# A layer of attention and feed-forward on one core: down's high products alone between z, u and scores, its float16 low products in one run before up

## The chip, the cores and the metric

The kernel runs on one core of a Trainium2 chip. The metric is the device time of one execution in microseconds (us), taken as the median of several executions. The profile shows one further execution with a record of nearly every instruction.

## The reference: what is computed

The input x has 8 sequences of 512 tokens with 256 features, all in float32. Each sequence goes through one block of local attention and one gated feed-forward with weights rounded to -1, 0 and 1:

```python
# x: (8, 512, 256); windows of W = 128 tokens, each sees itself and the window before
q, k, v = jnp.split(layernorm(x) @ w_attn.T, 3, axis=-1)
sim = jnp.where(keep, (q / W) @ k2.T, 0.0)       # per window of 128 queries, 256 keys
x = x + (jnp.square(relu(sim)) @ v2) @ w_o.T
# feed-forward, hidden width 704, weights quantised to -1, 0, 1
y = layernorm(x)
hidden = sigmoid(y @ quantize(w1).T) * (y @ quantize(w2).T)
x = x + hidden @ quantize(w3).T
```

## The kernel before

**Stages.** For each sequence `b` the kernel computes z = M·xᵀ (`z_products`, M is w_q and w_k multiplied together once), u = x·(w_v w_o) (`u_products`), the scores (`scores`), the attention sum (`attend`), the first feed-forward products (`up`, for w1 and w2) and the second one (`down`, for w3). TensorE (PE) computes all of them, and every one is split into a high and a low part so that float32 accuracy is kept: `x = hi + lo`, where hi is rounded to the PE's float32r form. After each product ScalarE (ACT) copies the PSUM bank out as the high part (`z_hi`, `u_hi`, `hid_hi`), and then VectorE (DVE) subtracts this from the same bank to get the low part (`z_lo`, `u_lo`). For the hidden layer GpSimd (POOL) makes the low part (`hid_lo`, in float16). The ternary weights need no low part, so `up` and `down` have a float32r product (high) and a float16 product (low) of each block: `w3T`/`hid_hi` and `w3T_16`/`hid_lo`.

**Banks.** `z`, `u`, `scores` and `attend` share the two banks `a_bank[0]` and `a_bank[1]`, each in halves h = 0 and 1. A product may only write a half when the stage before has been read out of it. `a_take` writes this as `pe.wait_ge(a_drained, turn - 1 + h)`. So the first half of u waits for the first `z_lo` of DVE, the second for the second, and scores waits for the two `u_lo` in the same way. `down` accumulates in `d_bank[0]` (tokens 0 to 255) and `d_bank[1]` (the rest).

**Chunks.** The hidden width of 704 makes six chunks (`NU` = 6): five of 128 rows (`HC` = 5) and a tail of 64. `up(b, n)` computes chunk n: two banks (w1 and w2) by two blocks of K, high and low, which is 8 matmuls of 512 columns, and 4 for the tail. `down(b, n)` adds chunk n to the output: 4 matmuls of 256 columns for high and 4 for low. The tail's high and low parts are stacked in one operand (`tail_st`), so that it has only 4, all float32r.

**Order.** All orders are written out by hand. The kernel is a pipeline over three sequences: step `a` (a = 2 to 7, of which 3 to 6 are a loop on the engines) runs z, u, scores and attend of sequence a, up of sequence f = a - 1 and down of sequence g = a - 2. On PE a step is z, down 0 and 1, u, down 2 and 3, scores, down 4 and 5, up 0 and 1, attend, up 2 to 5. On DVE a step begins with `z_low(a)`, then `stats_ahead(a + 1)`, `u_low(a)`, `norm1(a + 1)`, `x2_low_landed(f)`, `mask(a, ...)`; it ends with `hidden(f, 4)`, `turn2(a)`, which is a transposition of 128 by 1024 elements, and `hidden(f, 5)`. The instructions of one engine run in their written order.

**Lines in the profile.** L339 is the helper `three` (z, u, scores, attend), L423 `up`, L443 `down`. On DVE L773 is a low part from a bank, L781 the transposition, L870 `hidden`. On ACT L577 is a high part from a bank, L618 the gate, L628 `hid_hi`. L1051 is `hid_lo` on POOL.

Of the kernel before, what the change touches and what calls it, by code (L numbers as in the profile page):

```python
# [23 lines left out]
P = 128  # L24
# [21 lines left out]
def turn_of(b, stage, last):  # L46

    if isinstance(b, int) and (b, stage) in FIRST_TURNS:
        return FIRST_TURNS[b, stage]
    return b * 8 + {ZT: 6, UV: 8, SC: 10, YA: 12, X2T: 14}[stage]  # L50
# [9 lines left out]
def build(nc, x, w_attn, w_o, w1, w2, w3, out):  # L60
    B, T, D = x.shape
    H = w1.shape[0]
    NB = T // P
    KD = D // P
    HC = H // P
# [4 lines left out]
    NU = HC + 1  # L70
# [6 lines left out]
    with ExitStack() as ctx:  # L77
        def sb(name, shape, dt=F32):
            return ctx.enter_context(nc.sbuf_tensor(name, shape, dt))

        def bank(name):
            return ctx.enter_context(nc.psum_tensor(name, [P, 512], F32))

        def sem(name):
            return ctx.enter_context(nc.semaphore(name))
# [13 lines left out]
        w12T = sb("w12T", [P, KD, NCH, P], F32R)  # L99
        w3T = sb("w3T", [P, HC + 1, D], F32R)  # L100
        w12T_16, w3T_16 = sb("w12T_16", [P, KD, NCH, P], F16), sb("w3T_16", [P, HC, D], F16)
# [19 lines left out]
        x2T_hi, x2T_lo = sb("x2T_hi", [P, KD, T], F32R), sb("x2T_lo", [P, KD, T], F32R)  # L121
        x2T_lo16 = sb("x2T_lo16", [P, KD, T], F16)
# [7 lines left out]
        hid_hi, hid_lo = sb("hid_hi", [P, HC, T], F32R), sb("hid_lo", [P, HC, T], F16)  # L130
        tail_hi = sb("tail_hi", [TAIL, T], F32R)
        tail_st = sb("tail_st", [P, T], F32R)
# [4 lines left out]
        d_bank = [bank("d_bank0"), bank("d_bank1")]  # L137
# [24 lines left out]
        hid_hi_ready, hid_lo_ready, hid_lo_last = sem("hid_hi_ready"), sem("hid_lo_ready"), sem("hid_lo_last")  # L162
        d_full, out_ready = sem("d_full"), sem("out_ready")
# [138 lines left out]
        def _(pe):  # L302
# [40 lines left out]
            def z_products(b):  # L343

                x_hi, x_lo = xT_of(b)
                if not (isinstance(b, int) and b < 2):

                    pe.wait_ge(x_lo_ready, (b - 1) * KD)
                for m in range(KD):
                    bk = a_take(b, ZT, m, need=XT if isinstance(b, int) and b < 2 else None)  # L350
                    ms = slice(m * P, (m + 1) * P)
                    three(bk[:, :], [(m_hi[:, k, ms], m_lo[:, k, ms], x_hi[:, k, :], x_lo[:, k, :])
                                     for k in range(KD)]).then_inc(a_full, 1)

            def u_products(b):
                x_hi, x_lo = xT_of(b)
                for h in range(2):
                    bk = a_take(b, UV, h)
                    for j in (2 * h, 2 * h + 1):
                        js = slice(j * P, (j + 1) * P)  # L360
                        last = three(bk[:, (j % 2) * D:(j % 2 + 1) * D],
                                     [(x_hi[:, k, js], x_lo[:, k, js], wvo_hi[:, k, :], wvo_lo[:, k, :])
                                      for k in range(KD)])
                    last.then_inc(a_full, 1)

            def scores(b):
                x_hi, x_lo = xT_of(b)


                for h, parts in enumerate(([(0, 0, 0), (1, P, 2 * P)], [(3, 2 * P, 0), (2, 2 * P, 2 * P)])):  # L370
                    bk = a_take(b, SC, h, need=ZT)
                    for j, q0, c0 in parts:
                        js, qs = slice(j * P, (j + 1) * P), slice(q0, q0 + 2 * P)
                        last = three(bk[:, c0:c0 + 2 * P],
                                     [(x_hi[:, k, js], x_lo[:, k, js], z_hi[:, k, qs], z_lo[:, k, qs])
                                      for k in range(KD)])
                    last.then_inc(a_full, 1)
# [18 lines left out]
            def up(b, n):  # L396

                if isinstance(b, int) and b == 0 and n in (0, 1):

                    pe.wait_ge(prep_drained, len(FILLS12) - (n == 0))  # L400
                if n == 0:

                    if isinstance(b, int) and b in (0, B - 1):
                        pe.wait_ge(a_drained, turn_of(b, X2T, B - 1) + 2)
                    else:
                        pe.wait_ge(x2_lo_ready, b * KD)
                    if not (isinstance(b, int) and b == 0):
                        pe.wait_ge(w12_copied, len(COPIES12))
                again = not (isinstance(b, int) and b == 0 and n < 2)
                if again:  # L410
                    if n == 1:
                        pe.wait_ge(hid_ready, b * NU)
                    else:
                        pe.wait_ge(gate_ready, b * NU + n - 1)
                chunks = [n, HC + n] if n < HC else [2 * HC]
                first = isinstance(b, int) and b == 0
                for w, part, lows in ((w12T, x2T_hi, 0), (w12T, x2T_lo, 1) if first else (w12T_16, x2T_lo16, 1)):
                    for g, c in enumerate(chunks):
                        if again and lows == 0 and g == 1 and n != 1:

                            pe.wait_ge(hid_ready, b * NU + n - 1)
                        for k in range(KD):
                            last = pe.matmul(up_bank[n % 2][g][:, :], w[:, k, c, :], part[:, k, :],  # L423
                                             start=(lows == 0 and k == 0), stop=(lows == 1 and k == KD - 1))
                last.then_inc(up_full, 1)

            def down(b, n, tokens=range(NB)):

                if isinstance(b, int) and b == B - 1 and n >= NU - 2:

                    pe.wait_ge(hid_lo_last, n - (NU - 2) + 1)
                else:
                    pe.wait_ge(hid_lo_ready, b * NU + n + 1)
                if n == HC:

                    pe.wait_ge(hid_hi_ready, b * (NU + 1) + NU + 1)
                parts = [(hid_hi[:, n, :], w3T), (hid_lo[:, n, :], w3T_16)] if n < HC else [(tail_st[:, :], w3T)]
                for q, (part, w) in enumerate(parts):
                    for j in tokens:
                        if n == 0 and q == 0 and j % 2 == 0 and not (isinstance(b, int) and b == 0):  # L440

                            pe.wait_ge(out_ready, b * 2 + j // 2 - 1)
                        last = pe.matmul(d_bank[j // 2][:, (j % 2) * D:(j % 2 + 1) * D], part[:, j * P:(j + 1) * P],  # L443
                                         w[:, n, :], start=(n == 0 and j % 2 == 0 and q == 0),
                                         stop=(n == NU - 1 and q == len(parts) - 1), skip_group_check=True)
                        if n == NU - 1 and j % 2 == 1:
                            last.then_inc(d_full, 1)

            def turn_ternary(ns):

                for n in ns:
                    before = [m for m in range(n) if FILL_BANKS[m] is FILL_BANKS[n]]
                    if before:

                        pe.wait_ge(prep_drained, before[-1] + 1)
                    for q, (hi, lo) in enumerate(ternary_blocks(n)):
                        o = FILL_BANKS[n][:, q * P:(q + 1) * P]
                        pe.matmul(o, hi, ident_bf[:, :], start=True, stop=False)
                        last = pe.matmul(o, lo, nident_bf[:, :], start=False, stop=True)
                    last.then_inc(prep_full, 1)  # L460
# [24 lines left out]
            for e in range(KD):  # L485
                for c in range(KD):
                    last = pe.transpose(d_bank[1][:, e * D + c * P:e * D + (c + 1) * P], wo_n[:, c, e * P:(e + 1) * P],
                                        ident[:, :])
# [44 lines left out]
            def step(a):  # L533

                f, g = a - 1, a - 2
                z_products(a)
                down(g, 0)
                down(g, 1)
                u_products(a)
                down(g, 2)  # L540
                down(g, 3)
                scores(a)
                down(g, 4)
                down(g, 5)
                up(f, 0)
                up(f, 1)
                attend(a)
                for n in (2, 3, 4, 5):
                    up(f, n)

            first_step()
            step(2)
            with pe.Fori(3, B - 1) as i:
                step(i)
            step(B - 1)
            last = B - 1
# [614 lines left out]
```

## Time and profile before

| | |
|---|---|
| time, median of 3 runs | 243.9 us (243.7 to 245.59) |
| the profiled execution | 245.93 us, of which the span from the first to the last instruction is 244.1 us |
| PE busy | 231.4 us, 95% of the span |
| DVE busy | 192.5 us, 79% |
| ACT busy | 126.8 us, 52% |
| POOL busy | 121.7 us, 50% |
| mean granted TensorE clock | 0.983 of full speed |

An engine is busy while one of its instructions is open. PE's matmuls overlap, since the next one starts while the last still drains, so a busy PE says little by itself: the distance from one start to the next is what a matmul costs.

### The profile page before, as it was taken

The numbers are of one execution on the slowest core, as the hardware profiler recorded it, in microseconds if no ns is written. First come the engines' busy times: TensorE is split into PE (matmuls) and PEld (weight loads), VectorE is DVE, ScalarE is ACT, GpSimd is POOL, SyncE is SP. The second block draws the span as 40 slices with busy tenths as digits, with TensorE's granted clock in tenths as the row PEclk, the third lists the DMA queues.
The fourth block names the chain that finished last, engine by engine and source line by source line (L and its number), as shares of the span: only waits on it lengthen the run. The fifth ranks groups of instructions, "written<-read, shape, count | busy, mean of one in ns | idle before, by whom it ended". The sixth has DMA issues, their size and how long they took to land.

```text
span 244.1 us, 4583 instructions
## 1 busy us (share of the span) xinstructions
PE 231.4 (95%) x1498; PEld 188.4 (77%) x1498; DVE 192.5 (79%) x388; ACT 126.8 (52%) x226; POOL 121.7 (50%) x141
## 2 busy tenths in 40 slices
PE   7899999992899999999999999999999999999994
PEld 7689798871798769975897689777987699759573
DVE  3489988699779888988988988998898865574453
ACT  2276837724245473556456555457454737446461
POOL 2620864938633673266443764367226722576250
PEclk9999999997699999999999999999999999999998
DMA  7965520012210604051302303050306040200202
GB/s 221 342 221 175 166 93 3 1 22 66 50 39 0 175 1 86 3 134 38 69 17 58 114 12 74 7 165 0 86 0 172 0 89 0 84 6 1 86 3 86
DMA packets 18222, 18.08 MB, mean 74 GB/s; under 512 B 1184, under 2 KB 17952, under 8 KB 18208
## 3 DMA queue, kind: packets, MB, share of 16 engines
q1 hardware_dynamic: 17392, 17.11, 25.3%
q10 hardware_dynamic: 816, 0.79, 0.9%
q8 instruction: 8, 0.13, 0.2%
q14 instruction: 6, 0.05, 0.1%
HBM read 7.41 MB, written 4.19 MB: 48 GB/s over the span
## 4 chain that ended last, share of the span: by engine, by line
PE 83%; DVE 6%; POOL 3%; issue 3%; DMA 2%; ACT 2%; SPq 0%; DVEq 0%; POOLq 0%
PE a_bank L339 33%; PE up L423 29%; PE d_bank L443 17%; DMA wat<-in_L_attn_w_attn_dram 2%; PE d_bank L466 2%; DVE xn L767 1%; POOL rstd L1036 1%; DVE z_lo L773 1%; DVE above L910 1%; DVE below L910 1%; POOL at_lo L1058 1%; POOL w3T L1098 1%; DVE hid L870 1%; POOL hid_lo L1051 1%; ACT x2T_hi L577 0%
## 5 line engine op out<-in xcount | busy, mean ns | idle before, releaser
L1051 POOL TENSOR_TENSOR hid_lo<-hid,hid_hi 128x512 f16<-128x512 f32 x39 | 52.2, 1347 | 35.1 <-ACT hid_hi L628 34.9
L423 PE MATMUL up<-x2T_hi,w12T 128*128 128x512 f32 x176 | 54.4, 426 | 0.7 <-ACT w12T L642 0.6
L870 DVE TENSOR_TENSOR hid<-up,gate 128x512 f32<-128x512 f32 (+1 forms) x48 | 32.6, 679 | 19.1 <-ACT gate L618 13.2
L423 PE MATMUL up<-x2T_lo,w12T 128*128 128x512 f16 (+1 forms) x176 | 46.6, 383 | 0.0
L618 ACT ACTIVATE gate<-up 128x512 f32<-128x512 f32 x40 | 23.9, 596 | 30.7 <-PE up L423 30.7
L423 PEld LDWEIGHTS up<-x2T_hi,w12T 128*128 128x128 f32 x176 | 31.8, 189 | 9.3 <-ACT w12T L642 0.8
L1058 POOL TENSOR_TENSOR at_lo<-sc_sq,at_hi 128x512 fp32r<-128x512 f32 (+1 forms) x16 | 19.2, 1226 | 33.1 <-ACT at_hi L610 33.0
L767 DVE TENSOR_SCALAR xn<-xs,mv,rstd 128x256 f32<-128x256 f32 (+1 forms) x64 | 30.4, 526 | 2.4 <-POOL rstd L1036 1.9
L628 ACT ACTIVATE hid_hi<-hid 128x512 fp32r<-128x512 f32 x40 | 25.1, 628 | 13.7 <-DVE hid L870 13.2
L423 PEld LDWEIGHTS up<-x2T_lo,w12T 128*128 128x128 f16 (+1 forms) x176 | 15.8, 109 | 20.5 <-issue 11.3
L443 PE MATMUL d_bank<-w3T,hid_hi 128*128 128x256 f32 x160 | 27.8, 294 | 0.0
L755 DVE BATCH_NORM_STATS2 stats<-xs 128x6 f32<-128x256 f32 (+1 forms) x64 | 23.3, 413 | 4.3 <-DMA xs<-in_L_attn_x_dram 3.1
L443 PE MATMUL d_bank<-w3T,hid_lo 128*128 128x256 f16 x160 | 24.8, 275 | 0.0
L781 DVE STREAM_TRANSPOSE turned<-xn 128x1024 f32<-128x1024 f32 x12 | 24.5, 2039 | 0.1
L443 PEld LDWEIGHTS d_bank<-w3T,hid_hi 128*128 128x128 f32 x160 | 22.3, 189 | 1.1
L577 ACT ACTIVATE u_hi<-a_bank 128x512 fp32r<-128x512 f32 x16 | 9.6, 597 | 25.3 <-PE a_bank L339 25.3
L1033 POOL TENSOR_SCALAR veps<-mv 128x2 f32<-128x2 f32 (+1 forms) x25 | 4.9, 194 | 33.4 <-DVE mv L761 32.4
L1036 POOL TENSOR_TENSOR rstd<-veps,neg_half 128x2 f32<-128x2 f32 (+1 forms) x25 | 20.4, 817 | 2.1
L339 PE MATMUL a_bank<-xT_hi,m_hi 128*128 128x512 f32 x28 | 12.8, 458 | 5.6 <-issue 5.6
L609 ACT ACTIVATE sc_sq<-sc_pos 128x512 f32<-128x512 f32 (+1 forms) x16 | 9.2, 572 | 16.4 <-DVE sc_pos L835 16.2
L339 PE MATMUL a_bank<-u_hi,at_hi 128*128 128x256 f32 x56 | 17.2, 308 | 0.4 <-DVE z_lo L773 0.4
L773 DVE TENSOR_TENSOR u_lo<-a_bank,u_hi 128x512 fp32r<-128x512 f32 x16 | 10.9, 689 | 8.3 <-ACT u_hi L577 8.3
(131 smaller groups left out, 536.8 us busy)
## 6 DMA issues: line engine op xcount, KB each, us to landing
xs<-in_L_attn_x_dram SPq DMA_DIRECT2D x7, 512.0 KB, 3.4
out_dram<-xs SPq DMA_DIRECT2D x7, 512.0 KB, 3.2
wat<-turned SPq DMA_DIRECT2D x24, 128.0 KB, 2.7
w_n<-turned SPq DMA_DIRECT2D x24, 128.0 KB, 2.7
w_n<-in_L_ffn_w_dram SPq DMA_DIRECT2D x2, 640.0 KB, 6.0
w_n<-in_L_ffn_w_dram SPq DMA_DIRECT2D x1, 704.0 KB, 8.0
wat<-in_L_attn_w_attn_dram SPq DMA_DIRECT2D x1, 512.0 KB, 5.8
out_dram<-xs SPq DMA_DIRECT2D x2, 256.0 KB, 2.1
```

What stands on the lines that cost most here:

```text
L339: last = pe.matmul(out_ap, l, r, start=(at == 0), stop=(at == n - 1))
L423: last = pe.matmul(up_bank[n % 2][g][:, :], w[:, k, c, :], part[:, k, :], start=(lows == 0 and k == 0), stop=(lows == 1 and k == KD - 1))
L443: last = pe.matmul(d_bank[j // 2][:, (j % 2) * D:(j % 2 + 1) * D], part[:, j * P:(j + 1) * P], w[:, n, :], start=(n == 0 and j % 2 == 0 an ...
L618: g = act.activation(gate[:, n % 2, :], up_bank[n % 2][0][:, :], ACT.Sigmoid, scale=1.0 / FFN_UP)
L628: act.activation(hid_hi[:, n, :], hid[:, n % 2, :], ACT.Copy).then_inc(hid_hi_ready, 1)
L755: dve.bn_stats(stats[:, j, :], xblk(b, j)).then_inc(stats_done, 1)
L767: dve.tensor_scalar(xn[:, j, :], xblk(b, j), mv[:, j, 0:1], rstd[:, j:j + 1], ALU.subtract, ALU.mult).then_inc(xn_ready, 1)
L781: return dve.transpose(dst[:, :].rearrange("p (m g r) -> p m g r", m=4, r=32), src[:, :, :].rearrange("p j (k c m) -> p m (j k) c", c=32, ...
L870: dve.tensor_tensor(hid[rows, n % 2, :], up_bank[n % 2][1 if n < HC else 0][rows, :], gate[rows, n % 2, :], ALU.mult).then_inc(hid_ready, 1)
L1036: pool.tensor_tensor(rstd[:, blocks], veps[:, blocks], neg_half[:, blocks], ALU.pow).then_inc(rstd_ready, 1)
L1051: pool.tensor_tensor(o, i, h.bitcast(F32), ALU.subtract).then_inc(hid_lo_ready, 1)
L1058: pool.tensor_tensor(at_lo[:, h, cols], sc_sq[:, h, cols], at_hi[:, h, cols].bitcast(F32), ALU.subtract).then_inc(at_lo_ready, 1)
```

## The change

It does three things on PE, and nothing on the other engines. First, between z and u, and between u and scores, only the high products of two chunks of down are left (8 matmuls where there were 16), and after scores the high products of chunk 4 and the tail. Second, all low products of the five chunks, 20 matmuls, follow the tail in one run, first those of `d_bank[0]`, then those of `d_bank[1]`. Third, `up` computes the low products of chunks 0, 3 and 5 before the high ones, and those of 1, 2 and 4 after them. The closing part of the kernel, after step 7, keeps the old `down`.

```diff
@@ up @@
-                for w, part, lows in ((w12T, x2T_hi, 0), (w12T, x2T_lo, 1) if first else (w12T_16, x2T_lo16, 1)):
+                halves = [(w12T, x2T_hi), (w12T, x2T_lo) if first else (w12T_16, x2T_lo16)]
+                if n in (0, 3, 5):
+
+                    halves.reverse()
+                for q, (w, part) in enumerate(halves):
                     for g, c in enumerate(chunks):
-                        if again and lows == 0 and g == 1 and n != 1:
+                        if again and q == 0 and g == 1 and n != 1:
 
                             pe.wait_ge(hid_ready, b * NU + n - 1)
                         for k in range(KD):
                             last = pe.matmul(up_bank[n % 2][g][:, :], w[:, k, c, :], part[:, k, :],
-                                             start=(lows == 0 and k == 0), stop=(lows == 1 and k == KD - 1))
+                                             start=(q == 0 and k == 0), stop=(q == 1 and k == KD - 1))
@@ new beside down @@
+            def down_high(b, n):
+
+                pe.wait_ge(hid_hi_ready, b * (NU + 1) + n + 1)
+                for j in range(NB):
+                    if n == 0 and j % 2 == 0 and not (isinstance(b, int) and b == 0):
+
+                        pe.wait_ge(out_ready, b * 2 + j // 2 - 1)
+                    pe.matmul(d_bank[j // 2][:, (j % 2) * D:(j % 2 + 1) * D], hid_hi[:, n, j * P:(j + 1) * P],
+                              w3T[:, n, :], start=(n == 0 and j % 2 == 0), stop=False, skip_group_check=True)
+
+            def down_tail(b):
+
+                pe.wait_ge(hid_lo_ready, b * NU + HC + 1)
+                pe.wait_ge(hid_hi_ready, b * (NU + 1) + NU + 1)
+                for j in range(NB):
+                    pe.matmul(d_bank[j // 2][:, (j % 2) * D:(j % 2 + 1) * D], tail_st[:, j * P:(j + 1) * P],
+                              w3T[:, HC, :], start=False, stop=False, skip_group_check=True)
+
+            def down_lows(b):
+
+                for h in range(2):
+                    for n in range(HC):
+                        if h == 0:
+                            pe.wait_ge(hid_lo_ready, b * NU + n + 1)
+                        for j in (2 * h, 2 * h + 1):
+                            last = pe.matmul(d_bank[h][:, (j % 2) * D:(j % 2 + 1) * D], hid_lo[:, n, j * P:(j + 1) * P],
+                                             w3T_16[:, n, :], start=False, stop=(n == HC - 1), skip_group_check=True)
+                    last.then_inc(d_full, 1)
@@ step @@
                 z_products(a)
-                down(g, 0)
-                down(g, 1)
+                down_high(g, 0)
+                down_high(g, 1)
                 u_products(a)
-                down(g, 2)
-                down(g, 3)
+                down_high(g, 2)
+                down_high(g, 3)
                 scores(a)
-                down(g, 4)
-                down(g, 5)
+                down_high(g, 4)
+                down_tail(g)
+                down_lows(g)
                 up(f, 0)
                 up(f, 1)
                 attend(a)
```

How the instructions move is seen at three places. The first is PE between the last product of z and the first of u, in the loop (steps 3 to 6); `wvo_hi,xT_hi` is the first matmul of u. Before:

```order
L443 MATMUL d_bank<-w3T,hid_hi 128x256 [waits out_ready]
L443 MATMUL d_bank<-w3T,hid_hi 128x256
L443 MATMUL d_bank<-w3T,hid_hi 128x256 [waits out_ready]
L443 MATMUL d_bank<-w3T,hid_hi 128x256
L443 MATMUL d_bank<-w3T,hid_lo 128x256 x4
L433 REGISTER_ALU
L443 MATMUL d_bank<-w3T,hid_hi 128x256 [waits hid_lo_ready]
L443 MATMUL d_bank<-w3T,hid_hi 128x256 x3
L443 MATMUL d_bank<-w3T,hid_lo 128x256 x4
L320 REGISTER_ALU
L339 MATMUL a_bank<-wvo_hi,xT_hi 128x256 [waits a_drained]
```

And now:

```order
L460 MATMUL d_bank<-w3T,hid_hi 128x256 [waits out_ready]
L460 MATMUL d_bank<-w3T,hid_hi 128x256
L460 MATMUL d_bank<-w3T,hid_hi 128x256 [waits out_ready]
L460 MATMUL d_bank<-w3T,hid_hi 128x256
L455 REGISTER_ALU
L460 MATMUL d_bank<-w3T,hid_hi 128x256 [waits hid_hi_ready]
L460 MATMUL d_bank<-w3T,hid_hi 128x256 x3
L320 REGISTER_ALU
L339 MATMUL a_bank<-wvo_hi,xT_hi 128x256 [waits a_drained]
```

Sixteen matmuls stood between the end of z and the wait for `a_drained`, and now there are eight. Between u and scores it is the same.

The second place is PE from the end of scores to attend, in step 2 (not a loop, so that no register instruction stands between). Before:

```order
L443 MATMUL d_bank<-w3T,hid_hi 128x256 x4
L443 MATMUL d_bank<-w3T,hid_lo 128x256 x4
L443 MATMUL d_bank<-w3T,tail_st 128x256 x4
L423 MATMUL up_0<-x2T_hi,w12T 128x512 x2
L423 MATMUL up_1<-x2T_hi,w12T 128x512 x2
L423 MATMUL up_0<-x2T_lo,w12T 128x512 x2
L423 MATMUL up_1<-x2T_lo,w12T 128x512 x2
```

And now:

```order
L460 MATMUL d_bank<-w3T,hid_hi 128x256 x4
L468 MATMUL d_bank<-w3T,tail_st 128x256 x4
L478 MATMUL d_bank<-w3T,hid_lo 128x256 x20
L427 MATMUL up_0<-x2T_lo,w12T 128x512 x2
L427 MATMUL up_1<-x2T_lo,w12T 128x512 x2
L427 MATMUL up_0<-x2T_hi,w12T 128x512 x2
L427 MATMUL up_1<-x2T_hi,w12T 128x512 x2
L427 MATMUL up_0<-x2T_hi,w12T 128x512 x2
```

The sixteen low matmuls of chunks 0 to 3 have come here, and the run of float16 goes on into up.

The third place is the start of that run in the loop, where the waits can be seen. Now:

```order
L468 MATMUL d_bank<-w3T,tail_st 128x256 [waits hid_hi_ready]
L468 MATMUL d_bank<-w3T,tail_st 128x256 x3
L476 REGISTER_ALU
L478 MATMUL d_bank<-w3T,hid_lo 128x256 [waits hid_lo_ready]
L478 MATMUL d_bank<-w3T,hid_lo 128x256
L476 REGISTER_ALU
L478 MATMUL d_bank<-w3T,hid_lo 128x256 [waits hid_lo_ready]
L478 MATMUL d_bank<-w3T,hid_lo 128x256
```

A register instruction and a wait stand before every second float16 matmul, five times; before, each had eight matmuls behind it.

## Rows read from the trace of the kernel before

**Rows 1.** Stretches: us; busy (x) of PE, PEld, DVE, ACT, POOL; clock; DMA share; GB/s.

```profile
38.00:50.00 12.00, 11.72 (x87) 10.29 (x88) 9.10 (x18) 7.80 (x14) 8.68 (x9) 1.00 0.01 2
...
61.70:66.20 4.50, 4.45 (x12) 3.59 (x13) 3.77 (x4) 1.23 (x2) 3.17 (x5) 0.61 0.14 26
...
193.41:219.45 26.04, 26.04 (x171) 21.01 (x170) 16.58 (x31) 13.12 (x25) 12.23 (x13) 1.00 0.16 42
```

**Rows 2.** PE in step 5, from z to u: start us, us, instruction.

```profile
141.34 0.58 PE L339 MATMUL a_bank<-xT_hi,m_hi 128*128 128x512 f32 x1
141.75 0.40 PE L339 MATMUL a_bank<-xT_lo,m_hi 128*128 128x512 f32 x1
...
144.09 0.39 PE L339 MATMUL a_bank<-xT_hi,m_lo 128*128 128x512 f32 x1
144.32 0.64 PE L443 MATMUL d_bank<-w3T,hid_hi 128*128 128x256 f32 x4
144.80 0.61 PE L443 MATMUL d_bank<-w3T,hid_lo 128*128 128x256 f16 x4
145.16 0.72 PE L443 MATMUL d_bank<-w3T,hid_hi 128*128 128x256 f32 x4
145.72 0.61 PE L443 MATMUL d_bank<-w3T,hid_lo 128*128 128x256 f16 x4
146.09 0.37 PE L339 MATMUL a_bank<-wvo_hi,xT_hi 128*128 128x256 f32 x1
146.29 0.28 PE L339 MATMUL a_bank<-wvo_lo,xT_hi 128*128 128x256 f32 x1
```

**Rows 3.** DVE in step 5; in brackets the idle time before.

```profile
141.94 0.69 DVE L870 TENSOR_TENSOR hid<-up,gate 128x512 f32<-128x512 f32 x1 [0.65 <-POOL hid_lo L1051]
142.55 2.03 DVE L781 STREAM_TRANSPOSE turned<-xn 128x1024 f32<-128x1024 f32 x1
144.50 0.64 DVE L870 TENSOR_TENSOR hid<-up,gate 64x512 f32<-64x512 f32 x1
145.07 1.27 DVE L773 TENSOR_TENSOR z_lo<-a_bank,z_hi 128x512 fp32r<-128x512 f32 x2
...
147.81 0.38 DVE L761 BATCH_NORM_AGGREGATE mv<-stats 128x2 f32<-128x6 f32 x4 [0.15 <-DVE stats L755]
148.42 0.69 DVE L773 TENSOR_TENSOR u_lo<-a_bank,u_hi 128x512 fp32r<-128x512 f32 x1 [0.24 <-ACT u_hi L577]
```

**Rows 4.** POOL before the end of step 4, the low part that DVE waits for.

```profile
140.22 1.62 POOL L1051 TENSOR_TENSOR hid_lo<-hid,hid_hi 128x512 f16<-128x512 f32 x1 [0.90 <-ACT hid_hi L628]
```

**Rows 5.** DVE and PE in the opening part, where u waited for z_lo.

```profile
18.18 0.69 DVE L773 TENSOR_TENSOR z_lo<-a_bank,z_hi 128x512 fp32r<-128x512 f32 x1
...
18.93 0.39 PE L339 MATMUL a_bank<-wvo_hi,x2T_hi 128*128 128x256 f32 x1
...
19.15 0.28 PE L339 MATMUL a_bank<-wvo_lo,x2T_hi 128*128 128x256 f32 x1
```

**Rows 6.** PE in up, two float16 blocks of neighbouring chunks.

```profile
137.95 1.04 PE L423 MATMUL up<-x2T_lo,w12T 128*128 128x512 f16 x4
...
139.74 1.04 PE L423 MATMUL up<-x2T_lo,w12T 128*128 128x512 f16 x4
```

**Rows 7.** PE's z in step 3, and DVE's z_lo in steps 3, 7 and 2.

```profile
89.25 0.58 PE L339 MATMUL a_bank<-xT_hi,m_hi 128*128 128x512 f32 x1
...
92.90 1.27 DVE L773 TENSOR_TENSOR z_lo<-a_bank,z_hi 128x512 fp32r<-128x512 f32 x2
...
197.15 1.27 DVE L773 TENSOR_TENSOR z_lo<-a_bank,z_hi 128x512 fp32r<-128x512 f32 x2
...
65.31 0.69 DVE L773 TENSOR_TENSOR z_lo<-a_bank,z_hi 128x512 fp32r<-128x512 f32 x1 [0.54 <-ACT z_hi L577]
```

**Rows 8.** The two longest idle gaps of PE after 26 us.

```profile
38.28 1.20 PE L423 MATMUL up<-x2T_hi,w12T 128*128 128x512 f32 x4 [0.60 <-ACT w12T L642]
...
61.75 0.77 PE L339 MATMUL a_bank<-xT_hi,m_hi 128*128 128x512 f32 x1 [5.57 <-issue]
```

## The prediction

> **What bounds the kernel now.** I read the stretches first. A whole step shows PE busy for all of its 26.04 us at the full clock [rows 1], and z starts in step 3 at 89.25 [rows 7], in step 5 at 141.34 [rows 2] and in step 7 at 193.41 [rows 1]: two steps each in 52.08 and 52.07 us, so 26.04 us a step. Next I read PE's order of time between z and u: every matmul follows the one before at an even distance, with no idle time in brackets [rows 2]. So a step lasts as long as PE's matmuls, and whatever shortens these or makes PE wait counts in full, five or six times. Last I read DVE, since u may write the first half of the bank only after DVE's first `z_lo`. It starts at 145.07, well after z's end at 144.32 [rows 2, 3], and no idle time stands before it: DVE came late because it was busy. That is covered today by sixteen matmuls of down, and this is the place the change touches.
>
> **What the switch between float32r and float16 costs.** Narrow matmuls (256 columns) first. Four float32r take 0.48 us from 144.32 to 144.80, that is 0.119 each. In a float16 block of four, the last starts 0.61 - 0.27 = 0.34 us after the first (0.27 being one matmul's own open time), so 0.11 each. The starts of the two float16 blocks are 145.72 - 144.80 = 0.92 us apart [rows 2], and eight matmuls at these distances make 4 x 0.119 + 4 x 0.109 = 0.91. One change there and back therefore costs 0.01 us, and 0.015 at most. The first float32r after float16 is open for 0.37 instead of 0.28 us [rows 2], but its start is as much earlier, only 0.37 us after that of a block of four; counted by starts, nothing is lost. Wide ones (512 columns): float16 blocks are 139.74 - 137.95 = 1.79 us apart [rows 6]; z's float32r come every (144.09 - 141.75) / 10 = 0.234 us [rows 2], a float16 one every (1.04 - 0.38) / 3 = 0.22 us [rows 6], which makes 1.80 to 1.81 for eight. Here the switch costs nothing.
>
> **What the change removes.** A step has eleven float16 blocks now, five in down and six in up. After it there are four: down's lows with up's chunk 0, chunk 1, chunks 2 and 3, chunks 4 and 5. Seven pairs of switches go, five of them narrow: 5 x 0.015 = 0.07 us a step. Bounds: 0 from below, and 7 x 0.015 = 0.10 from above if the wide ones count as well. Over six steps 0.4 us (0 to 0.6). The closing part has the same down and one or two merged blocks in up: nothing. In step 1 both parts of up are float32r, and the new order changes nothing that another engine sees, since `up_full` comes after both parts anyway.
>
> **What the change adds: a wait before u.** Two blocks of float16 leave the stretch between z and u. Eight high matmuls take 0.95 us from 144.32, so u's first is due at 145.27 and its second at 145.39. It needs the first `z_lo`. The row at 145.07 holds two instructions in 1.27 us; one is open for about 0.67 us, so the first ends at 145.74. What PE does after such a release is seen in the opening part: `z_lo` ends at 18.18 + 0.69 = 18.87, u's first matmul starts at 18.93 and its second only at 19.15 [rows 5], 0.28 us after the release. In step 5 u's second matmul would start at 145.74 + 0.28 = 146.02, against 145.39 due: **0.63 us of waiting**.
>
> Is 145.07 bound to stay? Before `z_lo` DVE has the tail's `hidden`, the transposition of 2.03 us and `hidden(f, 4)`, and this one waited 0.65 us for POOL's `hid_lo` [rows 3], which ran from 140.22 to 141.84 and had itself waited for ACT's `hid_hi` [rows 4]. That chain starts at the end of up's chunk 3 on PE. So DVE is led by PE, and its `z_lo` keeps its distance to z whatever the step's length is: the wait comes back in each step rather than once. The distance is 145.07 - 141.34 = 3.73 us in step 5, 197.15 - 193.41 = 3.74 in step 7, and 92.90 - 89.25 = 3.65 in step 3 [rows 1, 2, 3, 7]. Step 2 is free: its z ran partly at the lower clock and took 4.45 us [rows 1], and `z_lo` ends at 65.31 + 0.69 = 66.0 [rows 7], before u is due at 66.20 + 0.95 = 67.15. So the sum has 0.55 once and 0.63 four times, **3.1 us**. Bounds: without the slow restart (release at 0.06 us, start at once) 0.53 a step, 2.6 us; with the PE work between chunk 3 and z shortened by a switch pair, which brings z but not DVE nearer, 0.65 a step, 3.3 us.
>
> **The second shield, between u and scores.** u would run from 145.80 to about 148.62 and eight high matmuls bring scores' first to 149.57. Its bank half is released by the first `u_lo`: DVE is through with its statistics at 147.81 + 0.38 = 148.19, ACT's `u_hi` comes 0.28 us earlier than now because u does, so `u_lo` starts near 148.2 and ends at 148.9 [rows 3]. That leaves 0.6 us: covered. The second half needs the second `u_lo`, about 1.42 us later, and is due 1.44 us later: covered as well. Down's tail is due at about 152.9, more than a microsecond after its `tail_st`, which POOL takes up once ACT is done with u. The moved lows were finished in the step before, and up comes later than now, so `x2_lo` and `at_lo` gain room. DVE's sum for the first half of sequence g comes a little earlier. I cost all these at nothing.
>
> **The sum.** 3.1 - 0.4 = +2.7 us. The profiled execution would go from a span of 244.1 to 246.8 us, and with the 1.8 us that lie around the span from 245.9 to 248.6; the median of the runs was 2.0 us below that execution, so I forecast 243.9 + 2.7 = **246.6 us**. With the bounds: 243.9 + 2.6 - 0.6 = 245.9 to 243.9 + 3.3 = 247.2.
>
> **Rivals.**
>
> *The shield holds.* If DVE came to `z_lo` 0.63 us earlier, only the saved switches would be left: 243.9 - 0.4 = **243.5 us**, on the faster side though within 1%. It could come so if the wait of 0.65 us for POOL vanished [rows 3]: POOL's `hid_lo` took 1.62 us there, and 1.3 us would release 0.3 of it. Against it: the chain begins with PE and nothing in it is changed. It decides where `z_lo` ends before 145.2. Halfway there the result would be near 245. Chance 0.12.
>
> *The switch is dear.* If the 0.09 us by which the first float32r of a block is longer [rows 2] were a real loss, seven a step would give back 0.63 us, and six steps 3.8 us: 243.9 + 3.1 - 3.8 = **243.2 us**. The starts speak against it. Chance 0.04.
>
> *More waits than one.* The run of lows has a wait and a register instruction before every second float16 matmul, thus every 0.22 us, where now each has eight matmuls behind it. Nothing in the trace shows such a density. If PE's sequencer fell behind by 0.05 to 0.1 us at each of five, a step would get 0.25 to 0.5 us more, and the whole 1.5 to 3: **248.1 to 249.6 us**. The same price would follow if the 0.6 us at scores were lost. Chance 0.13.
>
> *The clock falls.* Five new pauses could lower PE's clock. A gap of 5.57 us before step 2 did so: the stretch after it shows 0.61 of the clock (1.2 instead of 2.4 GHz in part of it), and z took 4.45 instead of 2.98 us [rows 1, 2, 8]. The gap of 0.60 us at 38.28 did not; the stretch around it shows 1.00 [rows 1, 8]. If each of the five cost the 1.5 us of that case, the result would be 246.6 + 7.4 = **254 us**. Chance 0.02. The Trainium skill, page "TensorE: Matmul & The Clock Gate", section "A second HAM failure mode: psum-queue depth-cycling", tells of a kernel in which short pauses between groups of matmuls made the clock go back and forth between its two levels; on this, the gap at 38.28 speaks against it here.
>
> **How the numbers follow.** The forecast has the chance that is left, 0.69. About 1% (2.4 us, so 246.3) is what can be told from no change. The forecast's own range, 245.9 to 247.2, lies on both sides of it, with some two thirds above: 0.46 slower, 0.23 the same. The two dear rivals add 0.15 to slower. The shield (0.12) and the switch (0.04) go to the same, but for 0.02 that I keep for faster. Slower 0.61, same 0.37, faster 0.02. The range leaves out the first two rivals below and the upper half of the third: 245.0 to 248.5.
>
> **What would show it.** In the changed profile, steps 3 to 7 should last 26.6 us from z to z, with PE idle about 0.5 us before u's first matmul, released by DVE's `z_lo`, and step 2 without it. Before scores, the tail and the lows there should be no gap, and the lows should come every 0.109 us. I am wrong if DVE's `z_lo` starts less than 3.3 us after z, if the step without its wait is shorter than 25.9 us, or if gaps stand at the lows.

## The result, and the profile after

| | before | after |
|---|---|---|
| time, median | 243.95 us of 4 runs (243.7 to 245.59) | 247.69 us of 4 runs (246.26 to 248.56) |
| ratio, with its 95% interval | | 1.0114 (1.0073 to 1.0154) |
| the profiled execution | 245.93 us, span 244.1 | 247.01 us, span 245.3 |
| mean granted TensorE clock | 0.983 | 0.985 |

The changed kernel is slower, by 1.1%. The median is 3.7 us above, but the two profiled spans differ by only 1.2 us. Both numbers contain something that is not the change: the opening part, which takes up to 1.8 us more in some executions than in others (last section), and z of step 2, which runs partly at the lower clock. The profiled pair can be split at that z. It starts at 61.75 us before and at 59.87 now, 1.9 us earlier, and takes 4.45 us before and 4.76 now. From its end (66.20 and 64.63) to the end of the span it is 177.9 and 180.7 us. There the loss is 2.8 us, and the steps show where.

The page of the changed kernel shows the same work with more idle time. PE is busy for 230.9 us against 231.4, and DVE for the same 192.5; the group of u's first product carries the wait:

```profile
PE 230.9 (94%) x1498; PEld 190.2 (78%) x1498; DVE 192.5 (78%) x388; ACT 126.6 (52%) x226; POOL 121.8 (50%) x141
...
L339 PE MATMUL a_bank<-wvo_hi,xT_hi 128*128 128x256 f32 x56 | 16.4, 292 | 1.9 <-DVE z_lo L807 1.9
```

The stretches from z to z, steps 2 to 6, and last z of step 2 alone (us; busy (x instructions) of PE, PEld, DVE, ACT, POOL; clock; DMA share; GB/s), against [rows 1]:

```profile
59.87:87.79 27.92, 27.92 (x169) 22.88 (x170) 23.25 (x46) 13.21 (x24) 13.62 (x17) 0.93 0.23 58
87.79:114.31 26.52, 26.21 (x170) 21.43 (x169) 23.34 (x46) 14.19 (x26) 13.31 (x15) 1.00 0.24 60
114.31:140.93 26.62, 26.22 (x170) 21.43 (x169) 23.31 (x46) 14.23 (x26) 13.44 (x15) 1.00 0.23 59
140.93:167.53 26.60, 26.22 (x171) 21.44 (x169) 23.30 (x46) 14.22 (x26) 13.46 (x15) 1.00 0.24 59
167.53:194.15 26.62, 26.22 (x171) 21.43 (x169) 23.30 (x46) 14.16 (x26) 13.44 (x15) 1.00 0.23 59
59.87:64.63 4.76, 4.76 (x12) 3.76 (x13) 3.72 (x4) 1.23 (x2) 3.12 (x5) 0.56 0.20 38
```

Before, PE was busy for all of a step of 26.04 us. Now steps 3 to 6 last 26.52 to 26.62, and PE is idle for 0.3 to 0.4 of them. Step 2 has no idle time; it is 0.4 us longer than before (27.92 against 89.25 - 61.75 = 27.50), and 0.3 of that is its z. The clock stays at 1.00 in steps 3 to 6. The four steps together grew from 104.16 us to 106.36, by 2.2; step 7 has the same wait.

Step 2 of the changed kernel, down's highs and u's first matmul, with no wait between them:

```profile
64.63 1.12 PE L460 MATMUL d_bank<-w3T,hid_hi 128*128 128x256 f32 x8
65.59 0.28 PE L339 MATMUL a_bank<-wvo_hi,xT_hi 128*128 128x256 f32 x1
```

PE in step 5 (start us, us, instruction; in brackets the idle time before, and what ended it), against [rows 2]:

```profile
140.93 0.39 PE L339 MATMUL a_bank<-xT_hi,m_hi 128*128 128x512 f32 x1
...
143.73 1.10 PE L460 MATMUL d_bank<-w3T,hid_hi 128*128 128x256 f32 x8
145.21 0.39 PE L339 MATMUL a_bank<-wvo_hi,xT_hi 128*128 128x256 f32 x1 [0.38 <-DVE z_lo L807]
145.44 0.28 PE L339 MATMUL a_bank<-wvo_lo,xT_hi 128*128 128x256 f32 x1
...
149.11 0.28 PE L339 MATMUL a_bank<-z_hi,xT_hi 128*128 128x256 f32 x1
...
151.97 0.64 PE L460 MATMUL d_bank<-w3T,hid_hi 128*128 128x256 f32 x4
152.45 0.63 PE L468 MATMUL d_bank<-w3T,tail_st 128*128 128x256 f32 x4
152.92 2.36 PE L478 MATMUL d_bank<-w3T,hid_lo 128*128 128x256 f16 x20
155.12 1.03 PE L427 MATMUL up<-x2T_lo,w12T 128*128 128x512 f16 x4
```

DVE at the same place, against [rows 3]:

```profile
141.36 0.69 DVE L904 TENSOR_TENSOR hid<-up,gate 128x512 f32<-128x512 f32 x1 [0.65 <-POOL hid_lo L1085]
141.97 2.03 DVE L815 STREAM_TRANSPOSE turned<-xn 128x1024 f32<-128x1024 f32 x1
143.92 0.64 DVE L904 TENSOR_TENSOR hid<-up,gate 64x512 f32<-64x512 f32 x1
144.49 1.27 DVE L807 TENSOR_TENSOR z_lo<-a_bank,z_hi 128x512 fp32r<-128x512 f32 x2
...
147.57 0.69 DVE L807 TENSOR_TENSOR u_lo<-a_bank,u_hi 128x512 fp32r<-128x512 f32 x1
148.99 0.69 DVE L807 TENSOR_TENSOR u_lo<-a_bank,u_hi 128x512 fp32r<-128x512 f32 x1 [0.73 <-ACT u_hi L611]
```

To be seen here: z's twelve matmuls give way to down at 143.73, which I call z's end, and `z_lo` starts 0.76 us later, as before (144.32 and 145.07). DVE has the same four pieces of work in a row, and the same wait of 0.65 us for POOL in front of them. The first `z_lo` ends at 144.49 + 0.67 = 145.16, and u starts at 145.21. Its second matmul, at 145.44, was due after the eight high ones and u's first, at 143.73 + 9 x 0.118 = 144.79: 0.65 us late. Only 0.38 of that stands in brackets. The rest is the end of the last high matmul, which is still open while nothing follows it, and the first distance of 0.23 instead of 0.118. Counted from z, the second matmul comes after 4.43, 4.53, 4.51, 4.53 and 4.51 us in steps 3 to 7, where 3.86 were due (twelve matmuls of z in 2.80, then 9 x 0.118): waits of 0.57, 0.67, 0.65, 0.67 and 0.65, **3.2 us** together. The lows take 155.12 - 152.92 = 2.20 us for 20, 0.11 each, and no gap stands at them or before scores (149.11).

### The profile page after: what moved, and what is told of

The parts are those of the page before. It is cut to its first block, busy times and chain, and to the rows that moved or that the text cites. A ratio compares the mean times of both kernels' runs of the same rounds, so it can differ in the third digit from the quotient of the medians.

```text
span 245.3 us, 4603 instructions
## 1 busy us (share of the span) xinstructions
PE 230.9 (94%) x1498; PEld 190.2 (78%) x1498; DVE 192.5 (78%) x388; ACT 126.6 (52%) x226; POOL 121.8 (50%) x141
## 4 chain that ended last, share of the span: by engine, by line
PE 61%; DVE 13%; issue 11%; POOL 8%; DMA 2%; ACT 2%; DVEq 1%; SPq 0%; POOLq 0%
PE a_bank L339 26%; PE up L427 18%; PE d_bank L478 5%; PE d_bank L447 4%; PE d_bank L460 4%; POOL hid_lo L1085 4%; POOL rstd L1070 2%; DMA wat<-in_L_attn_w_attn_dram 2%; DVE z_lo L807 2%; DVE hid L904 2%; DVE turned L815 2%; PE d_bank L499 2%; DVE xs L875 1%; DVE stats L789 1%; DVE xn L801 1%
## 5 line engine op out<-in xcount | busy, mean ns | idle before, releaser
L427 PE MATMUL up<-x2T_hi,w12T 128*128 128x512 f32 x176 | 50.7, 419 | 0.1
L427 PE MATMUL up<-x2T_lo,w12T 128*128 128x512 f16 (+1 forms) x176 | 44.3, 383 | 0.6 <-ACT w12T L676 0.6
L427 PEld LDWEIGHTS up<-x2T_hi,w12T 128*128 128x128 f32 x176 | 32.5, 188 | 8.8 <-DVE hid L904 0.5
L427 PEld LDWEIGHTS up<-x2T_lo,w12T 128*128 128x128 f16 (+1 forms) x176 | 17.2, 109 | 19.4 <-issue 5.7
L339 PE MATMUL a_bank<-wvo_hi,xT_hi 128*128 128x256 f32 x56 | 16.4, 292 | 1.9 <-DVE z_lo L807 1.9
L339 PE MATMUL a_bank<-xT_hi,m_hi 128*128 128x512 f32 x28 | 12.0, 428 | 5.6 <-issue 5.6
L460 PE MATMUL d_bank<-w3T,hid_hi 128*128 128x256 f32 x120 | 17.1, 281 | 0.0
L460 PEld LDWEIGHTS d_bank<-w3T,hid_hi 128*128 128x128 f32 x120 | 15.9, 189 | 0.5
L339 PE MATMUL a_bank<-z_hi,xT_hi 128*128 128x256 f32 x56 | 15.8, 282 | 0.0
```

Source lines behind the costliest of these rows:

```text
L339: last = pe.matmul(out_ap, l, r, start=(at == 0), stop=(at == n - 1))
L460: pe.matmul(d_bank[j // 2][:, (j % 2) * D:(j % 2 + 1) * D], hid_hi[:, n, j * P:(j + 1) * P], w3T[:, n, :], start=(n == 0 and j % 2 == 0), ...
```

## The experiments

The times of before that stand beside these runs have medians of 244.5 us (23 runs), 243.65 (1 run) and 244.99 (17 runs). Where the median can't carry a difference of a few tenths, the distance from z to z in the trace does; from one step to the next of a kernel it mostly repeats within 0.02 us, and step 3 differs from the later ones by up to 0.14. Step 2 is left out of this, since its length changes with the clock in its z.

**1. The lows of chunks 0 and 1 back between z and u.** The rest of the change stays.

```diff
                 z_products(a)
                 down_high(g, 0)
+                down_low(g, 0)
                 down_high(g, 1)
+                down_low(g, 1)
                 u_products(a)
...
-                    for n in range(HC):
+                    for n in range(2, HC):
```

> The changed kernel, but the low products of chunks 0 and 1 stand before u again, so that sixteen matmuls lie between z and u as in the kernel before; the lows of chunks 2 to 4 stay in one run before up. Theory (the wait for z_lo before u is the whole loss): no idle time of PE before u, a step of 26.00 us (26.04 less three narrow and the wide pairs of switches), against 26.60 in the changed kernel; time 243.7 us. Rival (the loss comes from the long float16 run, its waits or the new order of up): the step stays near 26.6 us.

Measured: 244.68 us, ratio to before 1.0017 (0.9986 to 1.0048). The stretch of step 5, and u's first matmul:

```profile
139.84:165.83 25.99, 25.99 (x170) 21.34 (x169) 23.32 (x46) 14.26 (x26) 13.44 (x15) 1.00 0.24 61
```

```profile
144.41 0.37 PE L339 MATMUL a_bank<-wvo_hi,xT_hi 128*128 128x256 f32 x1
```

The wait is gone, and in the steps the loss with it; the time itself did not fall below that of before by the few tenths expected, which is less than its interval can tell. The lows of chunks 2 to 4 still run in front of up, so neither such a run of twelve lows nor the missing shield before scores costs anything. The step is 0.05 us shorter than before, for five pairs of switches saved.

**2. Up's order alone, in the kernel before.**

```diff
+                halves = [(w12T, x2T_hi), (w12T, x2T_lo) if first else (w12T_16, x2T_lo16)]
+                if n in (1, 3, 5):
+                    halves.reverse()
```

> The kernel before with down untouched, and only up's order changed (chunks 1, 3 and 5 low first), which merges three pairs of wide float16 blocks in a step. Theory (a switch between float32r and float16 costs nothing with 512 columns): a step of 26.02 to 26.05 us against 26.04. Rival (the first float32r after float16 loses the 0.09 us or more by which it is open longer): 25.8 us or less.

Measured: 244.42 us in one run; a step in 26.013 us as the mean, against 26.04.

```profile
114.06:140.08 26.02, 26.02 (x171) 21.23 (x170) 23.29 (x46) 14.29 (x26) 13.44 (x15) 1.00 0.24 60
```

Three pairs of switches with 512 columns are worth 0.027 us a step, 0.009 each. That is a little more than the nothing expected, and far from the rival's 0.2.

**3. All five highs before u, all lows before scores.** The shield before u is then made of twenty high matmuls, and the lows still run in one piece. The tail ends the sum (`stop`, `d_full`).

```diff
-                down_high(g, 0)
-                down_high(g, 1)
+                for n in range(HC):
+                    down_high(g, n)
                 u_products(a)
-                down_high(g, 2)
-                down_high(g, 3)
+                down_lows(g)
                 scores(a)
-                down_high(g, 4)
                 down_tail(g)
-                down_lows(g)
...
-                if n in (0, 3, 5):
+                if n in (1, 3, 5):
```

> Another order with as few switches as the changed kernel: z, all twenty high matmuls of down, u, all twenty low ones, scores, tail, up with chunks 1, 3 and 5 low first. Both shields are longer than before (2.4 and 2.2 us). Theory: no wait before u or scores, a step of 25.97 us, time 243.5 us, 0.2% below the kernel before. Rival (fewer switches gain nothing, or scores 0.9 us later push mask and the attention low part onto PE's path): a step of 26.04 us or more, with idle time of PE before attend.

Measured: 244.83 us, ratio 1.0018 (0.9994 to 1.0042). The 243.5 us expected were not reached. From step 3 on it did what was looked for; step 2 has a wait of its own. The stretches of steps 2 and 5, and z's first matmul of step 3:

```profile
59.77:88.47 28.70, 27.87 (x169) 22.16 (x170) 23.89 (x46) 12.96 (x23) 13.56 (x17) 0.95 0.23 56
140.46:166.41 25.95, 25.95 (x170) 21.29 (x169) 23.21 (x46) 14.20 (x26) 13.41 (x15) 1.00 0.24 61
```

```profile
88.47 0.49 PE L339 MATMUL a_bank<-xT_hi,m_hi 128*128 128x512 f32 x1 [0.65 <-DVE xT_lo L835]
```

The same number of switches as in the changed kernel, no wait: 25.95 us, 0.09 less than before. What is lost to the change is therefore the wait before u and nothing in the run of lows, which is twenty long here too. In step 2 the next z waits for DVE's `xT_lo`, which follows the landing of x transposed.

**4. Twelve high matmuls before u, eight before scores.** The change with the shield four matmuls longer.

```diff
                 down_high(g, 0)
                 down_high(g, 1)
-                u_products(a)
                 down_high(g, 2)
+                u_products(a)
                 down_high(g, 3)
-                scores(a)
                 down_high(g, 4)
+                scores(a)
```

> The changed kernel with one more chunk of high products before u: chunks 0 to 2 (12 matmuls) between z and u, 3 and 4 between u and scores, only the tail and the lows after scores. Theory: the shield grows by 4 x 0.119 = 0.475 us, the wait shrinks by exactly this, from 0.62 to about 0.15 us, and the step from 26.60 to 26.13 us. If the wait came from a queue or the restart rather than from z_lo's time, it would not shrink one for one.

Measured: 246.32 us in one run. Steps 4 to 6 take 26.14 to 26.15 us, step 3 takes 26.01. Step 5 and PE in it:

```profile
141.63:167.77 26.14, 26.14 (x171) 21.43 (x169) 23.33 (x46) 14.29 (x26) 13.44 (x15) 1.00 0.24 60
```

```profile
144.43 1.58 PE L460 MATMUL d_bank<-w3T,hid_hi 128*128 128x256 f32 x12
145.93 0.38 PE L339 MATMUL a_bank<-wvo_hi,xT_hi 128*128 128x256 f32 x1
146.16 0.28 PE L339 MATMUL a_bank<-wvo_lo,xT_hi 128*128 128x256 f32 x1
```

Four matmuls of 0.118 us take 0.47, and the step is 0.46 shorter. DVE hasn't moved: `z_lo` starts at 145.21, 0.78 after z's end. u's second matmul is still 146.16 - (144.43 + 13 x 0.118) = 0.20 us late, where 0.15 had been expected. Here no idle time shows in brackets, and PE counts as busy for the whole stretch: only the distances tell that it waits.

**5. DVE's transposition halved, in the changed kernel.** This takes away what makes DVE late, and leaves out half of x transposed.

```diff
-                turn_blocks(turned2, xn2).then_inc(turned2_ready, 1)
+                if isinstance(b, int) and b == 1:
+                    turn_blocks(turned2, xn2).then_inc(turned2_ready, 1)
+                else:
+                    dve.transpose(turned2[:, 0:NB * D // 2].rearrange("p (m g r) -> p m g r", m=2, r=32),
+                                  xn2[:, :, :].rearrange("p j (k c m) -> p m (j k) c", c=32, m=4)[:, 0:2])\
+                       .then_inc(turned2_ready, 1)
```

> The changed kernel with DVE's transposition turn2 in the steps cut to half of its columns (the rest of the transposed data is stale, so this part of the computation is left out). DVE gets about 1 us back just before z_low. Theory (DVE's late z_lo makes PE wait): z_lo starts when ACT's z_hi is ready, about 2.65 us after z instead of 3.7, PE's wait before u is gone, a step of 25.97 us. Rival (the eight-matmul shield is too short for the bank's own turn of PE, ACT and DVE): PE still waits before u.

Measured: 245.19 us in one run, beside 243.65 for before on the same chip; but this execution is one with the longer opening (last section), and the steps tell the effect. Step 5, then PE and DVE in it:

```profile
140.96:166.92 25.96, 25.96 (x171) 21.37 (x169) 22.36 (x46) 14.17 (x26) 13.42 (x15) 1.00 0.24 61
```

```profile
143.76 1.11 PE L460 MATMUL d_bank<-w3T,hid_hi 128*128 128x256 f32 x8
144.70 0.28 PE L339 MATMUL a_bank<-wvo_hi,xT_hi 128*128 128x256 f32 x1
```

```profile
141.99 1.10 DVE L835 STREAM_TRANSPOSE turned<-xn 128x512 f32<-128x512 f32 x1
...
143.59 0.66 DVE L807 TENSOR_TENSOR z_lo<-a_bank,z_hi 128x512 fp32r<-128x512 f32 x1
144.59 0.69 DVE L807 TENSOR_TENSOR z_lo<-a_bank,z_hi 128x512 fp32r<-128x512 f32 x1 [0.34 <-ACT z_hi L611]
```

With the same eight high matmuls before u, no wait is left. The first `z_lo` now starts 2.63 us after z and is done 0.45 us before u. u's second matmul comes 3.86 us after z, which is what I take as due above. So DVE's work before `z_lo` is the cause.

**6. One instruction more on DVE in front of `z_lo`**, in the changed kernel and, as the counterpart, in the one before.

```diff
             def step(a, ahead):
                 f, g = a - 1, a - 2
+                dve.tensor_scalar(wo_n[:, :, :], wo_n[:, :, :], 1.0, None, ALU.mult)
                 z_low(a)
```

> The changed kernel with one more DVE instruction of 512 elements, about 0.3 to 0.6 us, ahead of z_low in every step (it writes a tile that is no longer used). Theory: DVE is the waited-for engine, so each step grows by the instruction's full length, and in step 2 (where z_lo waits for ACT) not at all.

> The kernel before with the same additional DVE instruction ahead of z_low. Theory: z_lo is ready at 145.80 with the release, u's second matmul needs it at 146.02 and is due at 146.29, so there is a slack of 0.27 us; the step grows by the instruction's length less 0.27 us, thus by 0 to 0.3 us, clearly less than in the changed kernel. If both grow alike, the wait in the changed kernel has another source.

Measured: 248.32 us with it after the change, 244.29 with it before (one run each, 243.65 for before without it). Step 5 of the first, DVE and PE there, and step 5 of the second:

```profile
141.17:168.10 26.93, 26.21 (x170) 21.44 (x169) 23.63 (x47) 14.23 (x26) 13.44 (x15) 1.00 0.23 58
```

```profile
144.72 0.41 DVE L1008 TENSOR_SCALAR wo_n<-wo_n 128x512 f32<-128x512 f32 x1
145.06 1.28 DVE L807 TENSOR_TENSOR z_lo<-a_bank,z_hi 128x512 fp32r<-128x512 f32 x2
```

```profile
145.79 0.39 PE L339 MATMUL a_bank<-wvo_hi,xT_hi 128*128 128x256 f32 x1 [0.72 <-DVE z_lo L807]
```

```profile
139.54:165.64 26.10, 26.10 (x172) 21.00 (x170) 23.59 (x47) 14.25 (x27) 13.41 (x15) 1.00 0.24 60
```

The instruction delays `z_lo` by 0.34 us. In the changed kernel the whole of it arrives in the step (26.60 to 26.93). In the one before 0.06 to 0.09 arrive in steps 4 to 6 and nothing in step 3, since u's second matmul stood 0.27 us later than a wait would have put it (146.29 against 146.02). This measures the old shield: it covered DVE with a quarter of a microsecond to spare, not more.

**7. Each step with the order that suits it.** Step 2 as in the changed kernel, since its slow z covers `z_lo`; from step 3 on the order of experiment 3.

```diff
                 z_products(a)
-                down_high(g, 0)
-                down_high(g, 1)
-                u_products(a)
...
+                if isinstance(a, int) and a == 2:
+                    down_high(g, 0)
+                    down_high(g, 1)
+                    u_products(a)
...
+                else:
+                    for n in range(HC):
+                        down_high(g, n)
+                    u_products(a)
+                    down_lows(g)
+                    scores(a)
+                    down_tail(g)
```

> The order of the changed kernel in step 2, where its wait does not arise, and from step 3 on the order with all high products before u and all low ones before scores. Theory: step 2 about 27.9 us or less (as in the changed kernel), steps 3 to 7 of 25.95 us; against the kernel before 0.43 us saved in five steps and 0.07 us in step 2, time 243.5 us if before is 244.0. Rival (what step 2 lost in the pure form of that order is a chance of the run and not of the order): step 2 as there, up to 28.7 us, and no gain.

Measured: 243.65 us (243.22 to 246.21, 12 runs) against 244.99 for before (17 runs), ratio 0.9973 (0.9942 to 1.0003). Steps 2 and 5:

```profile
59.66:87.53 27.87, 27.87 (x169) 22.88 (x170) 23.23 (x46) 13.21 (x24) 13.62 (x17) 0.93 0.23 58
...
139.44:165.39 25.95, 25.95 (x170) 21.30 (x169) 23.19 (x46) 14.20 (x26) 13.41 (x15) 1.00 0.24 61
```

This is the best version of the study: the wait of step 2 is gone and the 0.09 us a step are kept. Against the kernel before the interval just holds 1, so that it is faster is probable and not shown. Five steps save 0.45 us together; the rest of the 1.3 us between the two medians is not traced to the order.

**8. Experiment 3 once more**, to see if its step 2 belongs to the order or to one execution.

> The order with all high products before u and all low ones before scores, looked at a second time. Its first trace had steps of 25.95 us but a step 2 of 28.70 us, with PE waiting 0.65 us for xT_lo before step 3, behind a transfer that landed late. If this belongs to the order (scores 0.9 us later in step 2), the wait stands there again and step 2 has 28.5 us or more; if it was a late transfer of that run, step 2 has 27.5 to 28.0 us.

Measured: 244.75 us, one run. Step 2 lasts 29.09 us, and z of step 3 has waited again:

```profile
88.67 0.49 PE L339 MATMUL a_bank<-xT_hi,m_hi 128*128 128x512 f32 x1 [0.58 <-DVE xT_lo L835]
```

The wait belongs to the order. The two lengths of step 2 (28.70 and 29.09) hold z at the lower clock as well; from z's end on (64.05 and 64.58) the step takes 24.42 and 24.09 us, against 87.79 - 64.63 = 23.16 in the changed kernel. The four transfers that bring x transposed stand on SyncE's queue in step 2 like this (start us, us that the queue spent on them) in this run, in experiment 3 and in the changed kernel:

```profile
77.87 3.21 SPq L263 DMA_DIRECT2D wat<-turned  x4
```

```profile
77.32 3.52 SPq L263 DMA_DIRECT2D wat<-turned  x4
```

```profile
76.55 2.49 SPq L263 DMA_DIRECT2D wat<-turned  x4
```

They start 0.8 to 1.3 us later (1.4 later in both runs when counted from z's end) and the queue spends 0.7 to 1.0 us more on them. Why this order lengthens them was not tried and stays open.

## Why the prediction was right

**The cause, DVE's `z_lo`: right, and shown from both sides.** Take DVE's work away and the wait is gone (experiment 5); add to it and the step grows by as much (6); put matmuls back in front of u and it shrinks by their length (4) or goes (1, 3).

**The size of the wait: 0.63 us a step predicted, 0.65 to 0.67 measured in steps 4 to 7; 0.55 and 0.57 in step 3.** Together 3.2 us against 3.1. The restart took what the opening part had shown [rows 5]: u's second matmul starts 145.44 - 145.16 = 0.28 us after the release. The upper bound of 3.3 allowed for a pair of switches less between chunk 3 and z; whether the 0.02 to 0.04 us a step that were measured above 0.63 come from there is not shown, as they are at the limit of what the rows can tell. Of idle time in brackets I had said about 0.5 us, and it is 0.38.

**`z_lo` keeps its distance to z: right, with a caution about the number.** I had read 3.73 us, and the trace now shows 144.49 - 140.93 = 3.56. Nothing came earlier. Before, z's first matmul followed a float16 one and its record begins some 0.18 us early (0.58 long, the next 0.41 later [rows 2]); now it follows float32r and is 0.39 long. Measured from z's end the two are 0.75 and 0.76.

**The wait comes back in each step and step 2 is free: right.** Step 2's z took 4.76 us [rows 1: 4.45] at a mean clock of 0.56, and u followed the high matmuls with no gap.

**The switches: the sum right, the split not.** 0.08 us a step was saved (25.96 in experiment 5 against 26.04) and 0.07 predicted. But I had put it all on the five narrow pairs at 0.015 and nothing on the two wide ones. The runs show 0.05 for five pairs (experiment 1), 0.027 for three wide ones (2) and 0.09 for seven (3), four of them narrow: 0.009 for a wide pair, and 0.012 to 0.015 for a narrow one. The wide pairs were a term set at nothing that costs 0.009.

**Scores, the tail and the moved lows at nothing: right.** The first `u_lo` ended at 147.57 + 0.69 = 148.26, and scores' first matmul came at 149.11 without a wait: 0.85 us to spare, where I had 0.6.

**The sum: +2.7 predicted, +2.8 by the steps** (in steps 3 to 7 3.2 of waits, 0.4 saved). The time fits less well. The forecast of 246.6 us stands between the two lowest of the runs (246.26, 247.01, 248.36 and 248.56). Their median of 247.69 is 3.7 above that of before, and lies above the forecast's own range of 245.9 to 247.2. It is inside the whole range only because that was drawn up to 248.5 for the rival of more waits, which did not come about: that part is luck. What I did not foresee is how much a median of few runs moves with what is not the change, the opening and the clock in z of step 2.

**The rivals.** *The shield holds*: no, `z_lo` ended at 145.16, 0.49 us after u's first matmul was due (143.73 + 8 x 0.118 = 144.67). *The switch is dear*: no, 0.01 us a pair. *More waits than one*: no, 20 lows in 2.20 us. *The clock falls*: no, 1.00 in steps 3 to 6, though PE paused in each. The Trainium skill, page "TensorE: Matmul & The Clock Gate", section "A second HAM failure mode: psum-queue depth-cycling", has a kernel in which PE's short pauses between groups of matmuls made the clock go back and forth. This trace doesn't agree for its one pause of 0.4 us in each 26.6.

## What to carry to other kernels

Work that stands between two products on PE can be the cover for another engine, and its length counts, not what it computes: before moving it, read when the releasing instruction ends and compare that with the time at which the waiting matmul would be due. A merged order that keeps such covers is worth having for about 0.01 us a pair of switches, which a single uncovered wait of 0.65 us eats 60 times over. Read waits of PE from the distance between starts, since idle time in brackets shows only a part of them (0.38 of 0.65 us) or none (0 of 0.20).

## What the runs showed of the hardware

**The opening is longer in some executions.** The first eight matmuls that compose the weights took 3.53 us in the trace of before and 1.83 in that of after, with the same operands and code. PE there, before and after:

```profile
7.14 3.69 PE L466 MATMUL d_bank<-wat 128*128 128x256 f32 x8 [1.28 <-DMA wat<-in_L_attn_w_attn_dram]
10.67 0.60 PE L487 MATMUL d_bank<-ident,wo_n 128*128 128x128 f32 x4
```

```profile
6.95 1.99 PE L499 MATMUL d_bank<-wat 128*128 128x256 f32 x8 [1.07 <-DMA wat<-in_L_attn_w_attn_dram]
8.78 0.60 PE L520 MATMUL d_bank<-ident,wo_n 128*128 128x128 f32 x4
```

That is 0.44 us from one to the next against 0.23, a factor close to two, as between TensorE's levels of 1.2 and 2.4 GHz. A single one is open for 0.63 us (median) in the long form and 0.38 in the short. The granted clock is recorded as 1.00 in both stretches. But of the eleven traces, eight have the short form, two the long one (before and experiment 5), and one lies between (2.86 us, experiment 4), and in this one the record shows the level. PE in it, then the stretches before and after the record falls:

```profile
7.10 3.06 PE L499 MATMUL d_bank<-wat 128*128 128x256 f32 x8 [1.85 <-DMA wat<-in_L_attn_w_attn_dram]
```

```profile
7.10:7.60 0.50, 0.50 (x2) 0.47 (x3) 0.18 (x2) 0.00 (x0) 0.50 (x2) 1.00 1.09 363
8.50:9.00 0.50, 0.50 (x2) 0.41 (x2) 0.46 (x1) 0.00 (x0) 0.50 (x2) 0.50 0.93 262
```

At 0.50 its last four matmuls stand 0.42 to 0.43 us apart (8.25, 8.68, 9.11 and 9.53) and the last is open for 0.63 us, like those of the long form. So the lower level does give these lengths; that it was also at work where 1.00 is recorded is likely and not shown.

The times of a kernel are spread by something of the same size: before has 243.7, 243.9, 244.0 and 245.59, and the changed kernel 246.26, 247.01, 248.36 and 248.56. If the upper ones had the long opening, which can't be seen in runs without a profile, the change would cost 2.8 us among the lower ones (243.87 to 246.64 as means) and 2.9 among the upper ones, and the 3.7 between the medians would come from how many of four runs fell in each. This split is not shown: the 23 runs of before beside experiments 1 to 4 fill the stretch from 243.53 to 245.95 with no gap above 0.4 us. One more source is z of step 2 behind PE's gap of 5.6 us: it took from 4.28 us (experiment 3) to 5.05 (experiment 2) in the eleven traces, longer the more of its matmuls ran at the lower level.

**After a wait the first distance is longer.** u's first matmul after a release is followed by the second in 0.22 to 0.23 us instead of 0.118, in step 5 above as in the opening part [rows 5].
